# Mixed attention: a cross chunk's values in two halves of 256 query columns, with the fourth maximum between them

## The chip, the cores and the metric

The kernel runs on one core of one Trainium2 chip. The metric is the device time of one execution in microseconds (us); a time given as a median is over repeated runs. TensorE is called PE here, its weight loads PEld, VectorE DVE, ScalarE ACT, GpSimd POOL, SyncE SP.

## The reference

One decoder layer over 8 sequences of 512 tokens and 256 features, in float32, with a context of 1601 tokens of 128 features for each sequence. Cut to what matters:

```python
x = x + latent_attention(layernorm(x))                    # 16 heads of 64, causal, latent keys and values
xn = layernorm(x)
q, k, v = heads(xn @ Wq + bq), heads(xn @ Wk + bk), heads(xn @ Wv + bv)     # 16 heads of 16
y = softmax(causal(q @ k.T / 4)) @ v                      # self part, 512 keys
qc = heads(xn @ Wcq + bcq)
kc, vc = heads(ctx @ Wck + bck), heads(ctx @ Wcv + bcv)
y = y + softmax(qc @ kc.T / 4) @ vc                       # cross part, 1601 keys
x = x + y @ Wp + bp
x = x + mixture_of_experts(layernorm(x))                  # 8 experts, top 2, the last one a no-op
```

The change concerns the two softmax products in the middle, which the kernel computes in one block, the mixed attention.

## The kernel before, in words

The layer runs as stages one after the other: preparation, latent projections, latent attention, the projections of the second attention, the mixed attention, routing, experts. `mixed_attention` has 32 steps `it` (8 sequences times 4 quads of heads). A step handles four heads and goes through 17 chunks `c` of keys: 4 self chunks of 128 keys (causal, so chunk c covers the query columns from 128 c to 512) and 13 cross chunks of 128 keys over all 512 query columns, the last of them with 65 keys.

For each chunk PE does, in an order written out by hand (L1392 to L1405):

- `scores(it, c, 0)` and `scores(it, c, 1)` (L1368): for each, two matmuls, on rows 0 to 63 and rows 64 to 127 of the array, into `d_pS`. In self chunks the causal mask is added by small bf16 matmuls (L1373). ACT takes the exponentials of each result into `d_prob` (L1292), DVE has no part in that.
- between them "jobs", which find the row maxima for the softmax of the next step: groups 2c and 2c + 1, as a rule of two jobs each. A cross maximum is one matmul of 48 rows over 512 keys (L1339), its two jobs of a pair on either half of the rows; DVE reduces each result to a maximum (L1244). A self pair has masks too (L1318 to L1332) and stands in the even groups of chunks 5 to 10. A tail (L1344) covers the last 66 columns for four query tiles with four short matmuls; tails stand in the odd groups of chunks 9 and 16. A turn (L1349, L1352) transposes the maxima so that they can become a row of the queries; the cross turn (L1352) is the only job in the odd group of chunk 0. Sums (L1357) transpose finished outputs for DVE. Job number n writes slot n mod 3 of `d_pM`, and so waits until DVE has read job n - 3:

```python
if number >= RING:
    pe.wait_ge(job_read, number - RING + 1)
```

- `values(it, c)` (L1386): the product of probabilities and values for one chunk, one chunk late. There are four matmuls, one for each head, with 32 output columns each, on the four column quarters of the array; they accumulate in `d_pY` over all chunks. The profile has two matmul records for each of them, since the operands are float32.

The values stand between the last but one and the last job of the odd group, that is between the third and the fourth maximum of the chunk:

```python
for number in group_jobs[it, 2 * c + 1][:-1]:
    make(number)
if c > 0:
    values(it, c - 1)
elif it > 0:
    values(it - 1, CH - 1)
for number in group_jobs[it, 2 * c + 1][-1:]:
    make(number)
```

In the groups of c = 1 to 4 the values are those of self chunks; in those of c = 5 to 16 and of c = 0 (chunk 16 of the step before) those of cross chunks. The semaphore `pv_done` counts chunks whose values are done; ACT's copies of `d_pY` (L1285) and SP's loads of `d_v` two steps ahead wait for it. `exp_done`, `st_done`, `job_done` and `job_read` link PE with ACT and DVE.

Of the kernel before, what the change touches and what calls it, by code (L numbers as in the profile page):

```python
# [15 lines left out]
B, S, D = 8, 512, 256  # L16
DC = D // P
TT = S // P
# [8 lines left out]
CH = TT + CT  # L27
# [43 lines left out]
def at_least(engine, sem, value):  # L71

    if not isinstance(value, int) or value > 0:
        engine.wait_ge(sem, value)
# [993 lines left out]
def mixed_attention(nc, g):  # L1068
# [5 lines left out]
    with ExitStack() as ctx:  # L1074
# [8 lines left out]
        v = [r.sb(f"d_v_{k}", [P, CH, 4 * 2 * HW], F32) for k in range(K)]  # L1083
# [4 lines left out]
        prob = r.sb("d_prob", [P, K, 4, S], F32)  # L1088
# [6 lines left out]
        pY = r.ps("d_pY", [P, S])  # L1095
# [3 lines left out]
        st_done, exp_done, pv_done, y_ready, rec_done, mean_done, z_ready = (r.sem(n) for n in (  # L1099
            "d_st_done", "d_exp_done", "d_pv_done", "d_y_ready", "d_rec_done", "d_mean_done", "d_z_ready"))  # L1100
        block = ctx.enter_context(nc.Block())
        STEPS = B * QUADS
# [13 lines left out]
        jobs, first, group_jobs = [], {}, {}  # L1116
# [28 lines left out]
        def chunk(c):  # L1145

            if c < TT:
                return 0, c, c * P, P
            return 1, c - TT, 0, P if c < CH - 1 else LAST

        def prob_slot(it, c):

            return (it * CH + c) % K
# [125 lines left out]
        @block.scalar  # L1279
        def _(act):  # L1280
            def copy_sums(it, cross):
                act.wait_ge(pv_done, it * CH + (CH if cross else TT))
                if it > 0:
                    act.wait_ge(job_done, place[("sums", cross), it - 1] + 1)
                nc.scalar.activation(y[:, cross, :], pY[:, :], ACT.Copy).then_inc(y_ready, 1)  # L1285

            for it in range(STEPS):
                for c in range(CH):
                    _, _, lo, n = chunk(c)
                    for j in range(2):  # L1290
                        act.wait_ge(st_done, (it * CH + c) * 2 + j + 1)
                        nc.scalar.activation(prob[0:n, prob_slot(it, c), 2 * j:2 * j + 2, lo:S], pS[0:n, j, :, lo:S], ACT.Exp,  # L1292
                                             scale=HW ** -0.5).then_inc(exp_done, 1)
                    if c == 0 and it > 0:
                        copy_sums(it - 1, 1)
                    if c == TT:
                        copy_sums(it, 0)
            copy_sums(STEPS - 1, 1)

        @block.tensor  # L1300
        def _(pe):
# [58 lines left out]
            def scores(it, c, j):  # L1360
                cross, b, lo, n = chunk(c)
                k = it % K
                keys, qry = (kc, qc) if cross else (ks, qs)
                if b == 0 and j == 0:
                    pe.wait_ge((cross_row if cross else self_row)[k], (it // K + 1) * 32)
                at_least(pe, exp_done, (it * CH + c) * 2 + j - 1)
                for a in range(2):
                    last = nc.tensor.matmul(pS[0:n, j, a, lo:S], keys[k][half(a, PARTS + 1), j, b * P:b * P + n],  # L1368
                                            qry[k][half(a, PARTS + 1), j, lo:S], start=True, stop=bool(cross))
                if not cross:  # L1370
                    for s in range(2):
                        for a in range(2):
                            last = nc.tensor.matmul(pS[:, j, a, lo:lo + P], g["id_half"][half(a, 64), s, :],  # L1373
                                                    g["mask_t_half"][half(a, 64), s, :], start=False, stop=s == 1)
                last.then_inc(st_done, 1)

            def values(it, c):
                cross, j, lo, n = chunk(c)
                k = it % K
                if c == 0:  # L1380
                    pe.wait_ge(in_v[k], (it // K + 1) * 32)
                if j == 0:
                    at_least(pe, y_ready, 2 * it + cross)
                pe.wait_ge(exp_done, (it * CH + c) * 2 + 2)
                for h in range(4):
                    last = nc.tensor.matmul(pY[32 * h:32 * h + 32, lo:S], v[k][0:n, c, 32 * h:32 * h + 32],  # L1386
                                            prob[0:n, prob_slot(it, c), h, lo:S], start=j == 0, stop=c in (TT - 1, CH - 1))
                last.then_inc(pv_done, 1)

            for number in opening:  # L1390
                make(number)
            for it in range(STEPS):  # L1392
                for c in range(CH):
                    scores(it, c, 0)
                    for number in group_jobs[it, 2 * c]:
                        make(number)
                    scores(it, c, 1)
                    for number in group_jobs[it, 2 * c + 1][:-1]:
                        make(number)
                    if c > 0:  # L1400
                        values(it, c - 1)
                    elif it > 0:
                        values(it - 1, CH - 1)
                    for number in group_jobs[it, 2 * c + 1][-1:]:
                        make(number)  # L1405
            values(STEPS - 1, CH - 1)
            for number in closing:
                make(number)

# [505 lines left out]
```

## Time and profile before

| | us |
|---|---|
| median of 3 runs | 3181.0 |
| the three runs | 3172.66, 3181.0, 3188.45 |
| the profiled execution | 3188.57 |
| its span, first to last instruction | 3186.8 |
| mixed attention, first to last step (first cross turn to last values) | 1244.67 to 2760.14 |

The profile is of one execution of its own. Starts are in us from the span's start. Matmuls are pipelined: the duration shown for one includes its way through the array, so distances between starts say more than durations. Time in which an engine is idle is put down to the instruction that released it.

### The profile page before, as it was taken

Reading aid. Unit: us, or ns where it says so; the run is one execution under the profiler, and the core shown is the slowest. Engines: PE = TensorE matmul, PEld = TensorE weight load, DVE = VectorE, ACT = ScalarE, POOL = GpSimd, SP = SyncE. Lnnn points to the kernel's source line nnn. Section 1 sums busy time; section 2 is a strip of 40 time slices with the busy share of each in tenths; the row PEclk is TensorE's granted clock in tenths of the full one; section 3 lists DMA queues with packets and bytes.
Section 4 is the critical chain, followed back from the end, with each engine's and each line's share of the span. In section 5 each row is a group of like instructions: output and inputs, shape, how many; then the busy total and the mean of one; then the engine's idle time right before and its main releaser. Section 6 shows DMA issues by size and latency. Waiting matters only on the chain. (4 is left out here: it accounts for less than half of the span.)

```text
span 3186.8 us, 48870 instructions
## 1 busy us (share of the span) xinstructions
PE 2852.3 (90%) x18338; PEld 1643.7 (52%) x18338; DVE 2229.8 (70%) x4417; ACT 1463.0 (46%) x1853; POOL 604.9 (19%) x698
## 2 busy tenths in 40 slices
PE   6979999997898868999999999999999999754497
PEld 5755565554665644444444444444444444343487
DVE  5657777776445437888888888888888888265453
ACT  1423333333222212666666666666666666510232
POOL 0027777777000000000000000000000000023232
PEclk7989999999999995999999999999999999866699
DMA  5864444443698886244244234234234232221143
GB/s 195 310 208 126 127 127 127 126 124 102 230 312 297 293 272 127 51 89 86 61 85 92 62 78 93 61 78 93 61 79 93 62 78 49 63 82 48 56 122 63
DMA packets 276604, 389.23 MB, mean 122 GB/s; under 512 B 50605, under 2 KB 166667, under 8 KB 272176
## 3 DMA queue, kind: packets, MB, share of 16 engines
q1 hardware_dynamic: 258544, 358.11, 42.1%
q0 software_dynamic: 8640, 11.58, 1.7%
q10 hardware_dynamic: 9216, 16.78, 1.4%
q8 instruction: 134, 2.20, 0.3%
q14 instruction: 70, 0.57, 0.1%
HBM read 225.33 MB, written 164.86 MB: 122 GB/s over the span
## 5 line engine op out<-in xcount | busy, mean ns | idle before, releaser
L1292 ACT ACTIVATE d_prob<-d_pS 128x1024 f32<-128x1024 f32 (+4 forms) x1088 | 991.4, 947 | 572.6 <-PE d_pS L1368 385.7
L1244 DVE TENSOR_REDUCE d_part<-d_pM 128x1 f32<-128x512 f32 x1536 | 976.3, 683 | 187.6 <-PE d_pM L1339 177.6
L1339 PE MATMUL d_pM<-d_kc,d_qc 48*128 48x512 f32 x1536 | 631.0, 485 | 16.0 <-DMA d_kc<-c1h 4.7
L1368 PE MATMUL d_pS<-d_qc,d_kc 49*128 49x512 f32 (+1 forms) x1664 | 569.1, 462 | 2.3 <-ACT d_prob L1292 2.3
L1386 PE MATMUL d_pY<-d_prob,d_v 128*32 128x512 f32 (+4 forms) x4352 | 566.9, 594 | 0.6 <-ACT d_prob L1292 0.6
L1339 PEld LDWEIGHTS d_pM<-d_kc,d_qc 48*128 48x128 f32 x1536 | 268.6, 193 | 469.2 <-DVE d_part L1244 277.8
L697 ACT ACTIVATE b_prob<-b_pS 128x1024 f32<-128x1024 f32 (+3 forms) x256 | 180.3, 704 | 380.8 <-PE b_pS L754 380.8
L1215 POOL TENSOR_TENSOR d_z<-d_z,d_mean 128x256 f32<-128x256 f32 x32 | 23.1, 723 | 1518.3 <-DVEq L1268 1518.3
L1368 PEld LDWEIGHTS d_pS<-d_qc,d_kc 49*128 49x128 f32 (+1 forms) x1664 | 266.9, 188 | 29.0 <-ACT d_prob L1292 19.8
L664 DVE RECIPROCAL b_rec<-b_pY 128x128 f32<-128x128 f32 x256 | 240.9, 944 | 50.8 <-PE b_pY L773 50.8
L753 PE MATMUL b_pS<-b_q,b_k 128*128 128x512 f32 (+3 forms) x512 | 205.8, 402 | 0.0
L764 PE MATMUL b_pY<-b_prob,b_v 128*64 128x512 f32 (+3 forms) x1024 | 194.1, 458 | 0.7 <-POOL b_prob L608 0.7
L753 PEld LDWEIGHTS b_pS<-b_q,b_k 128*128 128x128 f32 x512 | 98.7, 193 | 157.0 <-ACT b_prob L697 89.6
L754 PE MATMUL b_pS<-b_q,b_k 97*128 97x512 f32 (+3 forms) x512 | 165.7, 324 | 0.0
L608 POOL TENSOR_SCALAR_AFFINE_SELECT b_prob<-b_prob 128x256 f32<-128x256 f32 x256 | 104.4, 408 | 318.8 <-ACT b_prob L697 312.1
L655 DVE TENSOR_REDUCE b_negm<-b_pM 128x1 f32<-128x384 f32 (+1 forms) x256 | 148.3, 579 | 22.9 <-PE b_pM L734 22.6
L1386 PEld LDWEIGHTS d_pY<-d_prob,d_v 128*32 128x32 f32 (+1 forms) x4352 | 87.0, 109 | 122.3 <-issue 100.8
L1239 DVE TENSOR_REDUCE d_negm<-d_pM 128x1 f32<-128x384 f32 (+1 forms) x256 | 146.9, 615 | 0.1
L619 POOL TENSOR_TENSOR b_acc<-b_acc,b_prob 128x512 f32<-128x512 f32 (+1 forms) x128 | 128.8, 1006 | 10.7
L1368 PE MATMUL d_pS<-d_qs,d_ks 49*128 49x256 f32 (+3 forms) x512 | 129.5, 358 | 0.0
L1029 PE MATMUL c_pO<-wvo,c_z 128*128 128x256 f32 x512 | 114.1, 384 | 5.9 <-DMA c_z<-z 5.9
L619 POOL TENSOR_TENSOR b_acc<-b_prob 128x768 f32<-128x768 f32 x64 | 116.9, 1826 | 5.3
(254 smaller groups left out, 4447.6 us busy)
## 6 DMA issues: line engine op xcount, KB each, us to landing
b_q<-q0h SPq DMA_DIRECT2D x128, 256.0 KB, 4.0
d_v<-v SPq DMA_DIRECT2D x32, 1024.0 KB
d_kc<-c1h SPq DMA_DIRECT2D x128, 200.2 KB, 7.1
v<-c_vx SPq DMA_DIRECT2D x32, 768.0 KB
q0h<-a_qh SPq DMA_DIRECT2D x16, 1024.0 KB, 4.5
q0l<-a_ql SPq DMA_DIRECT2D x16, 1024.0 KB, 7.5
b_q<-q0l SPq DMA_DIRECT2D x64, 256.0 KB, 4.3
z<-b_z ACTq DMA_DIRECT2D x64, 256.0 KB, 2.0
```

The source lines that it names most:

```text
L619: nc.gpsimd.tensor_tensor(cols, before, prob[k % 2][:, j, :, P * j:S], ALU.add).then_inc(acc_done, 1)
L655: nc.vector.tensor_reduce(negm[k][:, c:c + 1], pM[:, slot, 0:P * (t + 1)], AX.X, ALU.max, negate=True).then_inc(job_read, 1)
L664: nc.vector.reciprocal(rec[k % 2][:, part], pY[:, 1, part]).then_inc(rec_done, 1)
L697: nc.scalar.activation(prob[k % 2][:, j, :, P * j:S], pS[:, j % 2, :, P * j:S], ACT.Exp, scale=HD ** -0.5).then_inc(exp_done, 1)
L753: nc.tensor.matmul(out, k1[b][:, P * j:P * (j + 1)], q1[k][:, h, P * j:S], start=True, stop=False)
L754: last = nc.tensor.matmul(out, k2[b][:, P * j:P * (j + 1)], q2[k][:, h, P * j:S], start=False, stop=True)
L764: last = nc.tensor.matmul(pY[h * LD:(h + 1) * LD, 0, P * j:S], v[keys(it)][:, j, :], prob[k % 2][:, j, h, P * j:S], start=j == 0, stop=j = ...
L1244: nc.vector.tensor_reduce(part[k][:, c, n:n + 1], pM[:, slot, :], AX.X, ALU.max, negate=True).then_inc(job_read, 1)
L1292: nc.scalar.activation(prob[0:n, prob_slot(it, c), 2 * j:2 * j + 2, lo:S], pS[0:n, j, :, lo:S], ACT.Exp, scale=HW ** -0.5).then_inc(exp_do ...
L1339: nc.tensor.matmul(pM[:, slot, :], qc[k][half(a, PARTS), j, t * P:(t + 1) * P], kc[k][half(a, PARTS), j, n * S:(n + 1) * S], start=True, s ...
L1368: last = nc.tensor.matmul(pS[0:n, j, a, lo:S], keys[k][half(a, PARTS + 1), j, b * P:b * P + n], qry[k][half(a, PARTS + 1), j, lo:S], start ...
L1386: last = nc.tensor.matmul(pY[32 * h:32 * h + 32, lo:S], v[k][0:n, c, 32 * h:32 * h + 32], prob[0:n, prob_slot(it, c), h, lo:S], start=j == ...
```

## The change

The values of a cross chunk are computed in two halves, query columns 0 to 255 and 256 to 511, each with four matmuls of 256 columns. The last job of the odd group, as a rule the fourth maximum, is placed between the halves instead of after the whole. Self chunks' values stay whole and stay before that job. `pv_done` is raised by the second half. The last values of the last step stay whole. The accumulation starts with the first half only.

```diff
-            def values(it, c):
-                cross, j, lo, n = chunk(c)
+            def values(it, c, lo, hi):
+                cross, j, first, n = chunk(c)
                 k = it % K
-                if c == 0:
+                if c == 0 and lo == first:
                     pe.wait_ge(in_v[k], (it // K + 1) * 32)
-                if j == 0:
+                if j == 0 and lo == first:
                     at_least(pe, y_ready, 2 * it + cross)
-                pe.wait_ge(exp_done, (it * CH + c) * 2 + 2)
+                if lo == first:
+                    pe.wait_ge(exp_done, (it * CH + c) * 2 + 2)
                 for h in range(4):
-                    last = nc.tensor.matmul(pY[32 * h:32 * h + 32, lo:S], v[k][0:n, c, 32 * h:32 * h + 32],
-                                            prob[0:n, prob_slot(it, c), h, lo:S], start=j == 0, stop=c in (TT - 1, CH - 1))
-                last.then_inc(pv_done, 1)
+                    last = nc.tensor.matmul(pY[32 * h:32 * h + 32, lo:hi], v[k][0:n, c, 32 * h:32 * h + 32],
+                                            prob[0:n, prob_slot(it, c), h, lo:hi], start=j == 0 and lo == first, stop=c in (TT - 1, CH - 1), skip_group_check=True)
+                if hi == S:
+                    last.then_inc(pv_done, 1)
...
-                    if c > 0:
-                        values(it, c - 1)
-                    elif it > 0:
-                        values(it - 1, CH - 1)
+                    at, late = (it, c - 1) if c > 0 else (it - 1, CH - 1)
+                    cross, _, first, _ = chunk(late)
+                    middle = S // 2 if cross else S
+                    if at >= 0:
+                        values(at, late, first, middle)
                     for number in group_jobs[it, 2 * c + 1][-1:]:
                         make(number)
-            values(STEPS - 1, CH - 1)
+                    if at >= 0 and cross:
+                        values(at, late, middle, S)
+            values(STEPS - 1, CH - 1, 0, S)
```

## Rows read from the trace of the kernel before

**Rows 1.** The page: granted clock in 40 equal slices of the span, in tenths.
```profile
PEclk7989999999999995999999999999999999866699
```

**Rows 2.** Stretches: length, busy PE, PEld, DVE, ACT, POOL, granted clock, DMA; last row L1352 alone.
```profile
1348.02:1394.42 46.40, 45.32 (x355) 21.37 (x351) 39.54 (x71) 31.78 (x37) 1.30 (x2) 1.00 0.38 80
1394.42:1443.56 49.14, 48.09 (x355) 22.16 (x351) 39.71 (x71) 31.90 (x37) 1.28 (x2) 0.93 0.36 75
...
1964.89:2012.67 47.78, 46.71 (x354) 21.65 (x350) 39.71 (x71) 31.79 (x37) 1.28 (x2) 0.96 0.37 77
...
1972.20:1975.60 3.40, 3.30 (x26) 1.77 (x24) 3.40 (x7) 2.90 (x4) 0.40 (x1) 1.00 0.66 185
1975.62:1979.03 3.41, 3.41 (x17) 1.24 (x17) 1.73 (x4) 1.56 (x2) 0.00 (x0) 0.50 0.91 161
1298.90:2729.22 1430.32, 1398.15 (x10502) 649.67 (x10498) 1189.21 (x2128) 953.72 (x1081) 38.67 (x60) 0.97 0.36 75
...
1244.67:2729.22 1484.55, 8.69 (x31) 2.70 (x31) 0.96 0.36 75
```

**Rows 3.** Timeline of DVE, a plain chunk's maxima: start, us, engine, line, operation, idle before.
```profile
2002.32 2.48 DVE L1244 TENSOR_REDUCE d_part<-d_pM 128x1 f32<-128x512 f32 x4 [0.22 <-PE d_pM L1339]
```

**Rows 4.** Timeline of PE over one plain chunk.
```profile
2001.79 0.50 PE L1339 MATMUL d_pM<-d_kc,d_qc 48*128 48x512 f32 x1
2001.79 0.73 PE L1368 MATMUL d_pS<-d_qc,d_kc 49*128 49x512 f32 x2
2002.13 0.62 PE L1339 MATMUL d_pM<-d_kc,d_qc 48*128 48x512 f32 x2
2002.37 0.62 PE L1368 MATMUL d_pS<-d_qc,d_kc 49*128 49x512 f32 x2
2003.07 0.49 PE L1339 MATMUL d_pM<-d_kc,d_qc 48*128 48x512 f32 x1
2003.49 1.07 PE L1386 MATMUL d_pY<-d_prob,d_v 128*32 128x512 f32 x8
2004.48 0.50 PE L1339 MATMUL d_pM<-d_kc,d_qc 48*128 48x512 f32 x1
```

**Rows 5.** Timeline of PE where a self chunk's values have 256 columns.
```profile
1971.36 0.64 PE L1386 MATMUL d_pY<-d_prob,d_v 128*32 128x256 f32 x8
1971.93 0.50 PE L1339 MATMUL d_pM<-d_kc,d_qc 48*128 48x512 f32 x1
```

**Rows 6.** Timeline of PE in the last step, which has no maxima.
```profile
2751.45 0.74 PE L1368 MATMUL d_pS<-d_qc,d_kc 49*128 49x512 f32 x4
2752.12 0.64 PE L1386 MATMUL d_pY<-d_prob,d_v 128*32 128x512 f32 x4
```

**Rows 7.** Timeline of PE, chunks 9 and 10: tail, values, tail, values.
```profile
1988.13 0.63 PE L1344 MATMUL d_pM<-d_kc,d_qc 48*128 48x66 f32 x4
1988.69 1.06 PE L1386 MATMUL d_pY<-d_prob,d_v 128*32 128x512 f32 x8
1989.69 0.29 PE L1344 MATMUL d_pM<-d_kc,d_qc 48*128 48x66 f32 x1
...
1991.27 1.07 PE L1386 MATMUL d_pY<-d_prob,d_v 128*32 128x512 f32 x8
```

**Rows 8.** Timeline of PE in chunk 0: values, then the cross turn.
```profile
1963.90 1.06 PE L1386 MATMUL d_pY<-d_prob,d_v 65*32 65x512 f32 x8
1964.89 0.28 PE L1352 MATMUL d_pM<-ident,d_negm 128*16 128x128 f32 x1
```

**Rows 9.** Timeline of PE in chunk 7, which has a self pair.
```profile
1981.46 0.49 PE L1339 MATMUL d_pM<-d_kc,d_qc 48*128 48x512 f32 x1
...
1982.30 0.48 PE L1368 MATMUL d_pS<-d_qc,d_kc 49*128 49x512 f32 x1
```

**Rows 10.** Timeline of PE in chunk 12: self turn, then the values.
```profile
1997.07 0.28 PE L1349 MATMUL d_pM<-ident,d_negm 128*16 128x128 f32 x1 [0.31 <-DVE d_part L1244]
...
1998.09 0.64 PE L1386 MATMUL d_pY<-d_prob,d_v 128*32 128x512 f32 x4
```

## The prediction

> **What bounds the kernel now.** I read the page first: PE is the busiest engine, and the row of the granted clock shows most slices at 9 and some at 5 to 7 [rows 1]. So I asked next for stretches of the block that the change touches, cut where the cross turn (L1352) starts, which comes once a step. The block lasts from 1244.67 to 2760.14, 1515 of 3187 us. In one step of 47.78 us PE is busy 46.7, DVE 39.7 and ACT 31.8 [rows 2]. ACT is therefore no bound, and PE and DVE must be looked at in order of time.
>
> The timeline of DVE shows four maxima in 2.48 us, then 0.22 us of waiting for PE's fourth maximum, together a period of 2.70 us [rows 3]. PE's timeline shows the loop behind that number [rows 4]. I name a chunk's PE work S0 and S1 (two score matmuls each), M1 to M4 (maxima), V (values). The 64-row matmuls run two abreast: M4 beside the first of S0 at 2001.79, next pair at 2002.13 (0.34 later), next at 2002.37 (0.235 later). M3 could stand beside the last of S1 at about 2002.60, but starts at 2003.07. It needs the slot that M4 of the chunk before holds until DVE has read it: the read starts at 2002.32 and M3 0.75 later. Then V starts 0.42 after M3, the next M4 1.00 after V, DVE 0.54 after that M4. Sum: 0.75 + 0.42 + 1.00 + 0.54 = 2.71, the period within rounding. So V stands on the loop, PE has 3.07 - 2.60 = 0.47 us of slack in it, DVE 0.22.
>
> **What the change does to a plain chunk.** M4 moves between two V halves of 256 columns. It is out of the loop's long side, but it loses its partner, and V pays its ends twice. Terms, each a distance between starts:
> - V half: not in the trace as such, but self chunk 2 has V over exactly 256 columns: 1971.36 to 1971.93 = 0.57 [rows 5]. Two of them 1.14, against 1.00 before: +0.14.
> - M4 alone, then a V half: as M3 before V, 0.42 [rows 4]. Before, M4 cost only the shift of the pairing, since S0 ran beside it.
> - S0 as a pair, then the pairs M1/M2 and S1, then M3: 0.34 + 0.235 + 0.235 = 0.81. The last step, which has no maxima, shows a first pair of scores at 2751.45 and both pairs through by 2752.12, 0.67 later = 0.34 + 0.33 [rows 6]; so 0.33 is what V waits after a matmul whose weights were loaded in time.
> - M3 to V: 0.33.
> New period by PE alone: 0.57 + 0.42 + 0.57 + 0.81 + 0.33 = 2.70. Other limits: DVE's four reads 2.48. M3's slot: M1 starts 0.42 + 0.57 + 0.34 - 2.70 = -1.37 from M4's start, can be read 0.43 later, and three reads of 0.60 go ahead of M4's, which so starts at about +0.87; the slot is free 0.87 + 0.75 = 1.62 after M4; PE reaches M3 at 0.42 + 0.57 + 0.81 = 1.80, and its weight load about 1.6. That is just in time. The plain chunk changes a wait for work: 2.70 stays 2.70, and DVE's idle gap stays.
>
> The price of M4 between the halves is bounded from both sides: 0.33 (weights in time [rows 6]) and 0.42 (by itself [rows 4]); a half is bounded below by half of today's V, 0.50, and above by 0.57. All low ends give 2.47, which DVE's 2.48 then sets; all high ends give 2.79 (M3 at 0.42 too). I take 0.57 and 0.42, since each is the row of the same shape in the same neighbourhood. The Trainium skill, "TensorEngine Tiling (Array Packing)", Key Properties, says that a change of tiling mode drains TensorE; the change adds two such changes a chunk. By that rule nothing of M4 lies beside a half and the sum is 2.70 or more, not 2.47; the rows agree so far, as no V starts beside a 64-row matmul in them [rows 4, 5].
>
> **The other chunks of a step.** The halves stand in the groups of c = 0 and 5 to 16 (13 of 17). Plain ones are 13, 14, 15; 16 and 11 come out within 0.03 by the same sums.
> - c = 9 and 16: M4 is there the tail job of four short matmuls, until now beside S0. From V at 1988.69 over the tail at 1989.69 to V at 1991.27 it is 2.58 [rows 7]. New: 0.57 + 0.56 (the tail that stands ahead of V there, 1988.13 to 1988.69) + 0.57 + 1.26 (score pair 0.34, self pair with its masks and S1 until M3 at about 0.92, then V) = 2.96: +0.38. The same at c = 16, where masks of chunk 0 follow: +0.24.
> - c = 0: V is followed by the turn alone, 1.00 later [rows 8]. New 0.57 + turn 0.21 + 0.57, the 0.21 being there before too: +0.14.
> - c = 6 to 9: a self pair with masks; the last of S1 comes 0.84 after M4 (1982.30 against 1981.46) instead of 0.81 [rows 9] and M3 must follow rather than wait. The other three, read alike, have longer masks or score matmuls; my estimates are +0.18, +0.06, +0.06 and +0.10, together +0.40.
> - c = 12: from the turn to V is 1.02 now [rows 10], of it a wait for M1's read. With S0 and M1 starting later but the read taking the same 0.75, V moves to 1.94 after S0: +0.20.
> Sum: 0.38 + 0.24 + 0.14 + 0.40 + 0.20 = +1.36 us a step. Nothing of it is hidden, because each stands in PE's order where PE is now without slack. POOL, SP and the loads wait for pv_done, which comes in steps 0.35 us later at most; loads are two steps ahead. ACT's copy of chunk 0 moves with V by the same 0.35, and ACT has 16 us of idle time in a step [rows 2].
>
> **The clock decides what that is worth.** Steps come in three lengths: 46.40 at granted clock 1.00, 49.14 at 0.93, 47.78 at 0.96 [rows 2]. In the long ones the clock is 0.50 (1.2 GHz) for 6.8 us, in the middle ones for 3.4 us, from 10.7 us after the turn (11.2 in the long steps), after 3.4 us at full clock in which PE was busy 3.30. From 1298.90 to 2729.22 thirty steps take 1430.3, mean 47.68: the clock costs 1.28 us a step. Note that 46.40 + 49.14 is twice 47.77. The block begins with four such pairs of a short and a long step, and from 1821 on its nineteen steps are all 47.8 like the one shown: short steps are paid back by long ones, or every step has the mean. The low stretch comes and goes with where the step has slid to, and adds only what brings the mean to one value. If that holds for the new kernel, its undisturbed step, 46.40 + 1.36 = 47.76, is almost that value already, and low stretches become rare: mean 47.8 to 47.9, i.e. 0.1 to 0.2 more in 31 steps = +3 to +6 us. In the last step the halves stand back to back, 0.05 more in each of 12 chunks: +1 us. So +4 to +7 us, and I take the upper end. On the profiled execution's own 3188.6 that is 3196; the median of the three runs is 7.6 lower, and against it the forecast is 3188.
>
> **Rivals.**
> - Low stretch stays. The longer step still gets one low stretch each. Then 1.36 x 31 = +42 us: 3223. For: the spot after the self chunks is untouched, and V there becomes thinner. Against: the same program showed steps without it (1348.02). It decides from a low stretch in three of ten steps on: 1.36 + 0.3 x 1.38 - 1.28 = 0.5 a step, 16 us. Chance 0.26.
> - Split costs more: M3 late for its slot, all high ends, 2.79 instead of 2.70 in some eight chunks, +0.7 a step more, own step 48.5: with a low stretch now and then, +0.9 x 31 = +28 us: 3209. Chance 0.14.
> - Low ends, DVE becomes the bound: M4 is loaded while V still runs, plain chunk 2.48 to 2.50. For: DVE's 0.22 idle is exactly what the move frees. Against: V and 64-row matmuls never overlap now. Twelve blocks at -0.21 = -2.5, +1.36: -1.1 a step, x 31 = -35: 3146 if the low stretch stays. Chance 0.12.
> - The step is lengthened, but the clock absorbs it (forecast): 0.48.
>
> **Numbers.** A change under 0.5% (16 us) can hardly be told from none: the three runs already span 16 us. Faster by more: the DVE case, 0.12. Within: the forecast, and little else, 0.48. Slower: 0.26 + 0.14 = 0.40. Range: the forecast's own is 3178 to 3200; the two slower cases reach 3223 and a little more, so 3165 to 3228 leaves out the DVE case and a slow remainder.
>
> **What the profile after would show.** V as two groups of 8 matmuls over 256 columns, M4's start 0.57 after the first and the second 0.42 after M4; S0 0.57 later. DVE's idle before the fourth read gone or moved (about 0.2 before the first). M3 no longer preceded by a wait of some 0.5 of the weight load. V to V of plain chunks 2.70, of c = 9 to 10 2.96. A step without low stretch 47.7, and low stretches in few steps. The prediction is wrong if M4 starts while V's last matmuls run, if plain chunks come at 2.5, or if steps are 49 us with a clock of 0.96.

## The result and the profile after

| | before | after |
|---|---|---|
| median of the runs (4 each) | 3180.9 us | 3334.1 us |
| lowest and highest | 3172.7, 3188.5 | 3285.1, 3389.6 |
| the profiled execution | 3188.6 | 3389.6 |

The change makes the kernel slower, by 1.048 as a ratio of the medians. The measured ratio with its 95% interval, 1.037 [1.033, 1.042], is taken over the quicker two of the four executions of after, since they lie over 3% apart. The forecast of 3188 and its range up to 3228 missed.

The page's row of the granted clock, against [rows 1], shows where to look: in the mixed attention some slices are at 5 to 7, which before were all at 9.

```profile
PE 3079.8 (91%) x21658; PEld 1750.9 (52%) x21658; DVE 2241.6 (66%) x4417; ACT 1466.8 (43%) x1853; POOL 604.1 (18%) x698
...
PEclk8989999998999955697589999699999599966699
```

Stretches of the changed kernel's trace, with the columns of [rows 2]: two steps, then the time just before the clock falls and the stretch that follows, one whole step at the low clock, and the 31 steps.

```profile
2272.65:2320.71 48.06, 47.82 (x458) 22.69 (x454) 39.79 (x72) 31.73 (x37) 1.28 (x2) 1.00 0.36 77
2320.71:2368.69 47.98, 47.73 (x458) 22.68 (x454) 39.80 (x72) 31.75 (x37) 1.28 (x2) 1.00 0.35 78
...
2104.50:2108.40 3.90, 3.80 (x30) 2.24 (x28) 3.90 (x8) 3.31 (x4) 0.48 (x1) 1.00 0.59 169
2108.45:2183.49 75.04, 75.04 (x418) 31.91 (x417) 36.02 (x64) 29.05 (x32) 0.37 (x1) 0.50 0.22 47
...
1244.68:1415.40 170.72, 170.72 (x956) 74.86 (x955) 86.35 (x148) 69.40 (x77) 1.51 (x2) 0.50 0.22 48
...
1628.84:1710.23 81.39, 81.39 (x458) 35.60 (x455) 41.38 (x71) 32.78 (x37) 1.27 (x2) 0.50 0.21 46
1244.68:2928.53 1683.85, 1677.41 (x14062) 777.33 (x14061) 1240.45 (x2198) 989.57 (x1115) 38.64 (x60) 0.86 0.31 66
```

An undisturbed step, one without any time at clock 0.50, takes 48.0 us (median of 21), against 46.4 before. Falls to clock 0.50 are rare, three in 31 steps instead of 24, at the same place in the order of work, just before the values of chunk 5 (11.6 to 11.8 us after the turn, before 10.7 to 11.3). But each lasts 150, 75 and 75 us instead of 3.4 or 6.8, and the low clock with which the block begins lasts 171 us instead of 24. A step at that clock takes 81.4 us. The sum for the profiled executions, after's being the slowest of its four: the 31 steps went from 1484.6 to 1683.9, +199.3. Of that, 31 x (47.98 - 46.41) = 49 is the steps' own lengthening. The rest of after is 1683.9 - 31 x 47.98 = 196 of clock, against 1484.6 - 31 x 46.41 = 46 before: +150. Of these 150, the low clock with which the block begins has 61 (the first three steps take 213.1, that is 69 over three undisturbed ones, against 8 for the first step before), and the three falls have 89 (127 against 38 for the 24 falls before).

PE in one plain chunk, against [rows 4, 5]:

```profile
2309.09 0.64 PE L1387 MATMUL d_pY<-d_prob,d_v 128*32 128x256 f32 x8
2309.65 0.49 PE L1339 MATMUL d_pM<-d_kc,d_qc 48*128 48x512 f32 x1
2310.07 0.64 PE L1387 MATMUL d_pY<-d_prob,d_v 128*32 128x256 f32 x8
2310.64 0.50 PE L1368 MATMUL d_pS<-d_qc,d_kc 49*128 49x512 f32 x2
2310.99 0.40 PE L1339 MATMUL d_pM<-d_kc,d_qc 48*128 48x512 f32 x2
2311.22 0.40 PE L1368 MATMUL d_pS<-d_qc,d_kc 49*128 49x512 f32 x2
2311.46 0.39 PE L1339 MATMUL d_pM<-d_kc,d_qc 48*128 48x512 f32 x1
2311.78 0.64 PE L1387 MATMUL d_pY<-d_prob,d_v 128*32 128x256 f32 x8
```

Half 0.56, fourth maximum 0.42, half 0.57, scores to third maximum 0.82, then 0.32: 2.69 us, with no wait in it. DVE, against [rows 3], still idles 0.21 us a chunk:

```profile
2311.42 2.48 DVE L1244 TENSOR_REDUCE d_part<-d_pM 128x1 f32<-128x512 f32 x4 [0.21 <-PE d_pM L1339]
2314.11 2.48 DVE L1244 TENSOR_REDUCE d_part<-d_pM 128x1 f32<-128x512 f32 x4 [0.21 <-PE d_pM L1339]
```

At clock 0.50 nothing waits for DVE any more, and each piece of PE's work lies open. The same chunk in the low stretch, first half to first half, takes 1694.39 - 1689.65 = 4.74 us:

```profile
1689.65 1.08 PE L1387 MATMUL d_pY<-d_prob,d_v 128*32 128x256 f32 x8
1690.66 0.79 PE L1339 MATMUL d_pM<-d_kc,d_qc 48*128 48x512 f32 x1
1691.38 1.08 PE L1387 MATMUL d_pY<-d_prob,d_v 128*32 128x256 f32 x8
1692.39 0.79 PE L1368 MATMUL d_pS<-d_qc,d_kc 49*128 49x512 f32 x2
...
1694.39 1.08 PE L1387 MATMUL d_pY<-d_prob,d_v 128*32 128x256 f32 x8
```

### The profile page after: what moved, and what is told of

The parts are those of the page before. It is cut to its first block and busy times, and to the rows that moved or that the text cites. A ratio compares the mean times of both kernels' runs of the same rounds, so it can differ in the third digit from the quotient of the medians.

```text
span 3387.8 us, 55510 instructions
## 1 busy us (share of the span) xinstructions
PE 3079.8 (91%) x21658; PEld 1750.9 (52%) x21658; DVE 2241.6 (66%) x4417; ACT 1466.8 (43%) x1853; POOL 604.1 (18%) x698
## 5 line engine op out<-in xcount | busy, mean ns | idle before, releaser
L1387 PE MATMUL d_pY<-d_prob,d_v 128*32 128x512 f32 (+1 forms) x7672 | 706.4, 445 | 0.6 <-ACT d_prob L1292 0.6
L1339 PE MATMUL d_pM<-d_kc,d_qc 48*128 48x512 f32 x1536 | 621.5, 506 | 11.0 <-DMA d_kc<-c1h 4.2
L1368 PE MATMUL d_pS<-d_qc,d_kc 49*128 49x512 f32 (+1 forms) x1664 | 476.3, 518 | 2.0 <-ACT d_prob L1292 2.0
L1387 PEld LDWEIGHTS d_pY<-d_prob,d_v 128*32 128x32 f32 x7672 | 160.2, 114 | 254.0 <-issue 198.6
L1368 PEld LDWEIGHTS d_pS<-d_qc,d_kc 49*128 49x128 f32 (+1 forms) x1664 | 190.2, 201 | 194.8 <-issue 103.6
L619 POOL TENSOR_TENSOR b_acc<-b_acc,b_prob 128x512 f32<-128x512 f32 (+1 forms) x128 | 128.1, 1001 | 10.7
L1368 PE MATMUL d_pS<-d_qs,d_ks 49*128 49x256 f32 (+3 forms) x512 | 119.8, 391 | 0.0
```

The costliest lines, as they stand in the source:

```text
L619: nc.gpsimd.tensor_tensor(cols, before, prob[k % 2][:, j, :, P * j:S], ALU.add).then_inc(acc_done, 1)
L1339: nc.tensor.matmul(pM[:, slot, :], qc[k][half(a, PARTS), j, t * P:(t + 1) * P], kc[k][half(a, PARTS), j, n * S:(n + 1) * S], start=True, s ...
L1387: last = nc.tensor.matmul(pY[32 * h:32 * h + 32, lo:hi], v[k][0:n, c, 32 * h:32 * h + 32], prob[0:n, prob_slot(it, c), h, lo:hi], start=j ...
```

## Experiments

Thirteen more kernels ran, each timed beside the kernel before on the same chip. "Undisturbed" is the median step without a stretch at clock 0.50; "longest" is the longest such stretch that begins within the steps of the profiled execution; the low clock that the block inherits from the stage before is left out. Both are read from one execution of each kernel; of the kernel with the fourth first it is the quickest of four, of those with the change in chunks 5 to 12 and with the second scores twice the slowest. A change a chunk is one from 64-row matmuls to values or back.

| kernel | median us | ratio to before | undisturbed | longest |
|---|---|---|---|---|
| the change | 3334 | 1.037 [1.033, 1.042] | 48.0 | 150 |
| halves adjacent | 3187 | 1.0017 [1.0006, 1.0029] | 46.5 | 6.8 |
| fourth first, values whole | 3440 | spread too wide | 49.1 | 23.9 |
| change in chunks 13 to 16 | 3170 | 0.9966 [0.9953, 0.9979] | 46.6 | 6.8 |
| change in chunks 5 to 12 | 3305 | 1.039 [1.037, 1.042] | 47.7 | 51.2 |
| fourth paired with scores | 3560 | spread too wide | 48.3 | 75.1 |
| before, full self scores | 3150 | 0.991 [0.988, 0.994] | 46.6 | 3.4 |
| before, scores twice in 4, 5 | 3149 | 0.990 [0.988, 0.992] | 46.4 | none |
| change, scores twice in 4, 5 | 3214 | 1.012 [1.006, 1.018] | 48.0 | none |
| change, scores twice in 8, 9 | 3573 | 1.120 [1.115, 1.125] | 48.9 | 238.9 |
| change, second scores twice | 3649 | spread too wide | 50.3 | 78.5 |
| before, scores twice in 10, 11 | 3189 | 1.0012 [0.9993, 1.0031] | 47.1 | 6.8 |
| before, second scores twice | 3191 | 1.003 [1.002, 1.004] | 46.9 | 10.2 |
| change, values twice | 3581 | 1.124 [1.121, 1.127] | 59.2 | 10.2 |

### The two parts of the change, one at a time

The halves next to each other, the fourth maximum after both:

```diff
                     if at >= 0:
                         values(at, late, first, middle)
+                    if at >= 0 and cross:
+                        values(at, late, middle, S)
                     for number in group_jobs[it, 2 * c + 1][-1:]:
                         make(number)
-                    if at >= 0 and cross:
-                        values(at, late, middle, S)
```

> The halves are split as in the change, but stand next to each other, and the fourth maximum follows both, beside S0, as before. Both theories expect an undisturbed step of 46.4 + 13 x 0.05 = 47.1 us. Theory T (between the halves the fourth maximum leaves PE's work too thin at 1.2 GHz for the clock to rise again in cross chunks): stretches at clock 0.5 stay as short as before (3.4 to 7 us), total 3175 to 3200. Rival R (the short values matmuls of 256 columns alone keep the clock down): stretches of 75 us or more, total above 3270.

Measured 3187 us, ratio 1.0017 [1.0006, 1.0029]; the stretches are short again:

```profile
1242.90:2722.60 1479.70, 1446.45 (x14070) 782.48 (x14069) 1229.14 (x2198) 986.55 (x1116) 38.62 (x60) 0.97 0.36 75
2206.50:2209.90 3.40, 3.40 (x25) 1.65 (x27) 1.85 (x4) 1.68 (x2) 0.00 (x0) 0.50 0.92 175
2209.90:2254.30 44.40, 43.30 (x433) 23.52 (x432) 37.87 (x68) 30.09 (x35) 1.28 (x2) 1.00 0.29 66
2254.30:2261.10 6.80, 6.80 (x49) 3.87 (x53) 4.45 (x8) 3.74 (x4) 0.00 (x0) 0.50 0.92 151
```

So the short values matmuls alone do not lengthen the stretches. An undisturbed step cost +0.1 us, not the +0.65 expected: whole chunks keep a wait that hides it.

The fourth maximum moved ahead of whole values:

```diff
-                    if at >= 0:
-                        values(at, late, first, middle)
+                    if at >= 0 and not cross:
+                        values(at, late, first, S)
                     for number in group_jobs[it, 2 * c + 1][-1:]:
                         make(number)
                     if at >= 0 and cross:
-                        values(at, late, middle, S)
+                        values(at, late, first, S)
```

> Cross chunks' values stay whole, but come after the fourth maximum. The fourth then waits for the first maximum's slot: plain period 0.81 + 0.7 + 0.42 + 1.00 = 2.94, undisturbed step about 49.3 us. Theory T, if what counts is the 64-row matmul that stands alone for lack of a partner: long stretches at clock 0.5 here too, total above 3330. If it is the alternation of half values and maximum: short stretches, total 3240 to 3280. Rival R: no long stretches, since no values matmul is short.

Measured 3305 to 3504 us. The step came out about as expected, 49.1 (49.3), from the wait for the first maximum's slot; neither branch of the theory fits the totals. The stretches of the profiled execution are neither short nor as long as the change's: 10.2 and 23.9 us, eleven in all. But that was the quickest of the four. Its granted clock over the whole execution was 0.914; the other three, at 3404 to 3504 us, had 0.844 to 0.879, lower than any execution of the change (0.880 to 0.913). How long their stretches were is not known. So whole values with two changes a chunk can cost as much at the low clock as the change does, or more.

```profile
2184.50:2194.70 10.20, 10.20 (x48) 4.32 (x46) 5.32 (x11) 4.60 (x6) 0.00 (x0) 0.50 0.96 146
2010.40:2034.30 23.90, 23.90 (x113) 10.14 (x112) 11.29 (x21) 10.26 (x11) 0.00 (x0) 0.50 0.53 99
```

### The change in some chunks only

```diff
-                    middle = S // 2 if cross else S
+                    split = cross and c >= 13        # the other kernel: 5 <= c < 13
+                    middle = S // 2 if split else S
...
-                    if at >= 0 and cross:
+                    if at >= 0 and split:
                         values(at, late, middle, S)
```

> The change only in the groups of chunks 13 to 16; chunks 0 and 5 to 12 as before. Undisturbed step 46.4 + 0.24 = 46.6 to 46.7 us by the terms of the prediction. Theory T says that the clock falls at chunk 5 and rises at once, because the chunks that follow are as dense as before: stretches of 3.4 to 7 us, total 3175 to 3190. A rival by which the whole step's mean density counts (a third of the change's loss) expects some long stretches, total 3190 to 3250.

> The change only in the groups of chunks 5 to 12. Undisturbed step about 46.4 + 0.98 = 47.4 us. Theory T: a fall at chunk 5 lasts through the thin chunks and ends where chunk 13 brings the dense order back, so stretches of 20 to 45 us, total 3190 to 3300. The rival of mean density: stretches of 75 us as with the whole change, or none; not ones that end at chunk 13.

The first gave 3170 us, 5 us below what I expected, with stretches of at most 6.8 us, the second 3305 us with stretches of 51.2 us. All six of the latter begin 10.4 to 10.7 us after the turn and end 61.6 to 61.9 us after it. PE at that end, in the kernel with the change in chunks 5 to 12:

```profile
2358.29 1.08 PE L1387 MATMUL d_pY<-d_prob,d_v 128*32 128x256 f32 x8
...
2361.30 1.93 PE L1387 MATMUL d_pY<-d_prob,d_v 128*32 128x512 f32 x8
...
2365.46 1.93 PE L1387 MATMUL d_pY<-d_prob,d_v 128*32 128x512 f32 x8
...
2369.32 1.06 PE L1387 MATMUL d_pY<-d_prob,d_v 128*32 128x512 f32 x8
```

The whole values in the groups of chunks 13 and 14 (1.93 us each) run at the low clock, at 4.16 us distance instead of 4.74. Those in the group of chunk 15 run at the full clock again, which came back at 2368.7, 7.4 us after the first whole values. So the order inside the chunks that follow a fall decides how long the clock stays low. In my expectation the stretch (20 to 45) and the total (3190 to 3300) were too small; the place of its end was nearly right, two chunks early.

That the first kernel is faster than the one before, by 0.3%, goes with fewer falls, eight instead of 24: over its 31 steps the low clock costs 1467.9 - 31 x 46.58 = 24 us instead of 46. Why a step of 46.6 meets fewer of them is not shown.

### Pairing the fourth maximum

```diff
+            ahead = False
...
-                    scores(it, c, 0)
+                    if not ahead:
+                        scores(it, c, 0)
...
                     for number in group_jobs[it, 2 * c + 1][-1:]:
                         make(number)
+                    ahead = at >= 0 and cross and (it, c) != (STEPS - 1, CH - 1)
+                    if ahead:
+                        scores(it + (c == CH - 1), (c + 1) % CH, 0)
                     if at >= 0 and cross:
                         values(at, late, middle, S)
```

> The halves as in the change, but the first score matmuls of the next chunk are issued behind the fourth maximum, between the halves, so that no 64-row matmul of a plain chunk stands alone there; the number of changes between values and 64-row matmuls stays four a chunk. Plain period 0.57 + 0.67 + 0.57 + 0.91 = 2.72 us, undisturbed step 47.5 to 48.0. Theory A (the lone fourth maximum makes PE's work too thin at 1.2 GHz): stretches at clock 0.5 of 3.4 to 7 us, total 3180 to 3215. Theory B (the number of changes between the two kinds counts): stretches of 50 us and more as with the change, total above 3270.

As the theory of the changes (B) expected: 3429 to 3588 us, stretches of 71.7 and 75.1 us, and more of them than with the change (clock 0.76 over the steps against 0.86). A plain chunk at clock 0.50 takes 4.75 us here too. That the fourth maximum has no partner is not the cause.

```profile
1243.80:3122.20 1878.40, 1872.74 (x14062) 826.79 (x14061) 1248.60 (x2198) 1023.68 (x1116) 38.72 (x60) 0.76 0.28 59
2605.70:2677.40 71.70, 71.70 (x393) 29.23 (x391) 34.72 (x61) 28.62 (x30) 0.00 (x0) 0.50 0.20 40
```

### Keeping the clock from falling

On the kernel before, all 512 columns for self chunks 2 and 3, and in another kernel the scores of chunks 4 and 5 issued twice; the latter also on the changed kernel:

```diff
+                    at = 0 if not cross and b >= 2 else lo
-                    last = nc.tensor.matmul(pS[0:n, j, a, lo:S], ...
+                    last = nc.tensor.matmul(pS[0:n, j, a, at:S], ...      # full self scores
...
-                for a in range(2):
+                for a in range(2) if c not in (TT, TT + 1) else (0, 1) * 2:     # scores twice
```

> The kernel before, with the score matmuls of self chunks 2 and 3 run over all 512 query columns; the columns that the mask excludes are computed and not used. Extra work for PE in a part of the step where DVE is busy without a pause. If that is the thin part after which the clock falls: fewer stretches at clock 0.5, undisturbed step 46.4 to 46.6, total 3145 to 3175. If the thin part lies later (chunks 4 and 5): falls as before, total 3175 to 3195.

> The kernel before, with the score matmuls of chunks 4 and 5 issued twice, the second time over the same result: 8 more 64-row matmuls a step, in pairs, 4 x 0.235 = 0.94 us of PE's time, of which about half lies in PE's slack. If the clock falls because PE's work there is thin, the stretches at clock 0.5 go: undisturbed step 46.6 to 47.2, total 3145 to 3175, faster than before. If not, the falls stay and the total is 3180 to 3200.

> The changed kernel with the same doubled score matmuls in chunks 4 and 5. If the fall at chunk 5 is what starts the long stretches, none starts after the first steps: undisturbed step 48.2 to 48.9, total 3200 to 3260, the rest being the stretch with which the block begins. If falls come without the thin part too, the total stays at 3280 to 3390.

Full self scores: 3150 us, one fall instead of 24. Scores twice: 3149 us, no fall at all, undisturbed step 46.4 as before, although PE does eight matmuls more a step. Both beat the kernel before by 1%, with intervals that leave 1 out. The change with scores twice: 3214 us, and in the profiled execution no fall either:

```profile
1258.60:2689.00 1430.40, 1397.82 (x11014) 669.91 (x11010) 1218.91 (x2185) 979.62 (x1109) 38.67 (x60) 1.00 0.36 76
```
```profile
1258.30:2738.20 1479.90, 1473.00 (x14228) 710.92 (x14226) 1227.00 (x2185) 978.06 (x1108) 38.66 (x60) 1.00 0.35 74
```

The first row is the kernel before with scores twice, the second the change with them. Their difference, 49.5 us for 31 steps at the full clock, is the change's own price, 1.6%. By the medians it is 65 us (3214 against 3149), since the four executions of the change with scores twice lie in two pairs, 3195 to 3198 and 3230 to 3234; the upper pair ran at 0.933 over the whole execution instead of 0.945, so it met some low stretch that the profiled one did not.

### What keeps the clock down

Extra matmuls inside the low stretch, in the changed kernel: scores twice in chunks 8 and 9, then the second pair of scores twice in chunks 6 to 16. As a control, scores twice in chunks 10 and 11 of the kernel before.

```diff
-                for a in range(2):
+                for a in range(2) if c not in (8, 9) else (0, 1) * 2:      # the control: (10, 11)
...
+                for a in range(2) if c < 6 or j == 0 else (0, 1) * 2:      # second scores twice
```

> The changed kernel with the score matmuls of chunks 8 and 9 issued twice. The fall at chunk 5 stays where it is (10 to 12 us after the turn), since chunks 4 and 5 are as in the change. If the clock rises again as soon as denser PE work comes, the stretches at clock 0.5 end in chunk 9 or 10, about 20 to 30 us long instead of 75; undisturbed step 48.5 to 49, total 3220 to 3290. If the place of the extra work does not matter, the stretches stay at 75 us and the total above 3300.

> The changed kernel with the second pair of score matmuls issued twice in chunks 6 to 16: the same four changes a chunk between values and 64-row matmuls, but more work between them. 11 x 0.235 = 2.6 us more a step, undisturbed 50.6 us. If the number of changes keeps the clock down, stretches stay at 75 us, total above 3400. If it is how much work PE gets done per time at 1.2 GHz, the stretches shorten to 10 to 50 us, since the extra pair makes up for part of the drains only; total 3280 to 3350, most of it from the longer step.

> The control for the doubled score matmuls of chunks 4 and 5: the kernel before with those of chunks 10 and 11 issued twice instead. If the gain there came from keeping the clock up at chunk 5, there is none here: falls at 10 to 12 us after the turn as before, undisturbed step 46.4 to 47.4, total 3175 to 3210. If doubled scores make any place faster, the total is 3150 or less.

On the changed kernel the long branch of both expectations came. With chunks 8 and 9 doubled, stretches of 75 to 239 us run straight through them (3573 us); that they would grow I had not expected. With all second scores doubled, 13 stretches last 75.1 us and one 78.5 (3649 us), though a chunk has more work between its changes. The control: 3189 us, with nine falls left at the same place (10.4 to 11.1 us after the turn) and a step longer by 0.6 us, which takes back what fewer falls give. So the gain needs the extra matmuls at chunks 4 and 5. The median of the kernel with all second scores doubled hides a wide spread, 3392 to 3757 us, and the profiled execution is the slowest.

That left two readings: four changes a chunk, or values that are too small a part of the time. Each was tried without the other: the second scores twice on the kernel before, and both halves twice on the changed kernel.

```diff
-                for h in range(4):
+                for h in range(4) if not cross else (0, 1, 2, 3, 4, 5, 6, 7):
+                    again, h = h > 3, h % 4
...
-                                            ... start=j == 0 and lo == first,
+                                            ... start=j == 0 and lo == first and not again,
```

> The kernel before (whole values, two changes a chunk) with the second pair of score matmuls issued twice in chunks 6 to 16. At clock 1.0 the extra 0.235 us fits into PE's slack of 0.47 us in plain chunks: undisturbed step 46.4 to 47.6. At clock 0.5 a chunk takes about 4.28 + 0.43 = 4.7 us, so values are as thin there as in the changed kernel. If the number of changes counts: stretches at clock 0.5 of 3.4 to 10 us, total 3175 to 3215. If thin values count: stretches of 20 to 75 us, total above 3250.

> The changed kernel with both halves of a cross chunk's values issued twice (numerator and denominator of the cross part both double, all 13 chunks alike but for the last of each quad's order, so that the quotient is the same). Four changes a chunk, values twice as much: 0.43 us more a half at clock 1.0, undisturbed step 48.0 + 13 x 0.9 = 59 to 60 us, total 3530 to 3560 without long stretches. If the number of changes keeps the clock down: stretches of 75 us and more, total above 3650. If thin values do: stretches of 3.4 to 10 us, total 3530 to 3580.

The first came out as the count of changes would have it, the second as thin values would. The number of changes alone is not it. Four changes with values twice as long (all cross chunks alike, so the quotient is the same) have stretches of 3.4 to 10.2 us, and their total of 3581 is nearly all step length, 31 x 59.2 us. The fourth first, above, has two changes and stretches of 23.9 us. The other reading, thinned values, is weakened less than it seems: with two changes a chunk and the second scores twice the stretches are 3.4 to 10.2 us (3191 us), but the values are not as thin there as in the change.

```profile
1975.30:1985.50 10.20, 10.20 (x53) 5.42 (x53) 5.93 (x11) 4.71 (x5) 0.00 (x0) 0.50 0.92 138
```
```profile
2341.90:2352.10 10.20, 10.20 (x70) 4.79 (x69) 4.53 (x8) 3.83 (x4) 0.00 (x0) 0.50 1.00 153
```

The first is from the kernel before with second scores twice, the second from the change with values twice.

How thin they are can be read from the first two values groups after a fall, those of chunks 5 and 6, at clock 0.50. In this order: before, before with second scores twice, fourth first, the change (the first half of each).

```profile
1310.66 1.94 PE L1386 MATMUL d_pY<-d_prob,d_v 128*32 128x512 f32 x8
1314.98 1.93 PE L1386 MATMUL d_pY<-d_prob,d_v 128*32 128x512 f32 x8
```
```profile
1976.85 1.93 PE L1386 MATMUL d_pY<-d_prob,d_v 128*32 128x512 f32 x8
1981.60 1.93 PE L1386 MATMUL d_pY<-d_prob,d_v 128*32 128x512 f32 x8
```
```profile
2011.68 1.93 PE L1387 MATMUL d_pY<-d_prob,d_v 128*32 128x512 f32 x8
2016.73 1.93 PE L1387 MATMUL d_pY<-d_prob,d_v 128*32 128x512 f32 x8
```
```profile
2109.05 1.08 PE L1387 MATMUL d_pY<-d_prob,d_v 128*32 128x256 f32 x8
...
2114.25 1.08 PE L1387 MATMUL d_pY<-d_prob,d_v 128*32 128x256 f32 x8
```

The distances are 4.32, 4.75, 5.05 and 5.20 us for the same columns of values, and the longest stretches of the profiled executions 6.8, 10.2, 23.9 and 150 us. The change with second scores twice has 5.63 us and stretches of 75 to 79. So stretches grow where the same values are drawn out over more time at the low clock, whether by changes between the two kinds of matmul or by more score matmuls, and doubling the values undoes it. The fourth first costs 0.73 us there with two changes a chunk, so drains are not the only thing that draws a chunk out. This is a reading of the runs. None of them varies one quantity in steps, the profiled executions are single ones, and why the clock stays down is open.

## Why the prediction was wrong

**What bounds the kernel: right.** The loop over the third and the fourth maximum and its 0.47 us of slack on PE were there. "Halves adjacent" used the slack: its extra work cost 0.1 us a step.

**The plain chunk: right.** Predicted 2.70 by PE alone, measured 2.69, each term within 0.01. DVE's idle gap stayed at 0.21. The drains were real: the rule of the Trainium skill, "TensorEngine Tiling (Array Packing)", Key Properties, that a change of tiling mode drains TensorE, agrees with the 0.42 and the 0.57 of the trace, in which the maximum and the halves start one after the other, never together. The rival in which DVE becomes the bound is out.

**The other chunks: right in place, sized too small.** Predicted +1.36 us a step, measured 47.98 - 46.41 = +1.57. From the first half in chunk 9 to that in chunk 10 it is 3.08, where I had 2.96, since each tail costs its 0.57 and the two scores, the self pair and the third maximum behind it took 1.39 instead of 1.26:

```profile
2296.32 0.64 PE L1387 MATMUL d_pY<-d_prob,d_v 128*32 128x256 f32 x8
2296.88 0.63 PE L1344 MATMUL d_pM<-d_kc,d_qc 48*128 48x66 f32 x4
2297.45 0.64 PE L1387 MATMUL d_pY<-d_prob,d_v 128*32 128x256 f32 x8
2298.01 0.50 PE L1368 MATMUL d_pS<-d_qc,d_kc 49*128 49x512 f32 x2
...
2299.40 0.64 PE L1387 MATMUL d_pY<-d_prob,d_v 128*32 128x256 f32 x8
```

By itself this is 49 us, 1.6%: on the median before it gives 3230, already 2 us above the stated range.

**The clock: this step failed.** It said that the low stretch "adds only what brings the mean to one value", so that a longer step would be paid by fewer falls. The falls did become rare, as it said; whether for its reason, a step close to the mean value, no run tested. But I took their length, 3.4 to 6.8 us, as a given of the chip, when it was a property of the order of work that follows the fall. All rows for it came from a kernel whose chunks bring the clock back at once. In the new order they don't, and a fall then costs 32 us instead of 1.4 to 2.8: a step of 75.1 and one of 52.9 for two of 48.0. "Low stretch stays" had the right sign and the wrong size for the same reason: 1.38 us a fall. None of the rivals let a stretch grow. The low clock with which the block begins had no term at all: it went from 24 to 171 us and makes 61 of the +150.

**Which part of the change did it.** Not the split alone (adjacent halves: 3187). Not the missing partner of the maximum (paired: 3560). It is where the fourth maximum stands: between the halves, in chunks 5 to 12 alone already (3305). Ahead of whole values it does harm too, so the halves are not needed for it: 3305 to 3504 us, of which 31 x (49.11 - 46.41) = 84 are the longer step, and the low clock costs 1604.0 - 31 x 49.11 = 82 us in the quickest execution against 46 before. The harm comes once the clock is low, by a fall at chunk 5 or from the stage before: with the fall prevented, the change costs its own 49.5 us, 1.6%, in the profiled executions (3198 against 3147). Why the clock then stays low is open, as said above.

## What to carry to other kernels

Price a new order of TensorE's work at both clock levels: what is hidden by a wait at 2.4 GHz lies open at 1.2 GHz, and an order that draws the same work out can stay at 1.2 GHz for 75 to 239 us, up to three steps. Where the granted clock falls at a fixed place of a loop, look at how thin PE's work is just before it: redundant matmuls placed in PE's slack there gave 1%, the best result of this study, and the same matmuls a few chunks later gave nothing. And splitting a block of matmuls costs its ends twice (0.57 + 0.57 against 1.00 us): next to each other the halves hid that in PE's slack, with the maximum between them there was no slack left.

## What the runs showed of the hardware that was not expected

- PE can stay at granted clock 0.50 while its records, whose ends are modelled, are busy without a gap: 75.04 of 75.04 us, and 170.72 of 170.72 at the block's beginning. The Trainium skill, "TensorE: Matmul & The Clock Gate", Part 1, describes the low level as the default that sustained activity releases. In these stretches PE was busy all the time by the profile and the clock stayed down, so a busy PE in the profile is no sign that the clock will rise; here the measurement decides.
- More work made the kernel faster: eight redundant score matmuls a step, clock 1.00 over 1430 us where it had been 0.97, 3149 against 3183 us beside it.
- Such kernels spread: executions of the change lie 3.2% apart, of the kernel without falls 0.2%. The granted clock goes with the time: 0.913 at 3285 us, 0.903 at 3315, 0.891 at 3353, 0.880 at 3390. The sums above are for the last of these.
